# V and O stages of a recurrent block: where the weights' magnitudes are read, who subtracts the mean of y, how many x buffers the second pass of O has

## The edit

- The magnitudes have three buffers in V and in O's first pass, and a fourth of its own for O's second pass. V takes 80 units, in its first 58 steps (before: 92 in 64); O's first pass takes 32, one a step; O's second pass takes 16, one every second step in half 0 and one a step from step 33 on in half 1. Before, O took 36 in its first 28 steps.
- VectorE, not GpSimd, subtracts the mean of y (`less_mean`), the subtraction of a unit issued between the two products of the unit before it. The units that lie inside V begin one step later.
- In O's second pass the x tiles go through four buffers, two of them over `sumy` and `sumq`, in both halves. Tile 17 (tile 1 in half 1) waits for the last magnitude of the first pass, and the next two for the last unit of `norm`.
- The mean of w2 is finished later: after x tile 5, and its matmul at step 53 in place of 33. GpSimd loads the pieces of Wo right after V.

```diff
-ABS_V, ABS_O = 92, 36
+W1_EARLY = 28
+ABS_V, ABS_O, ABS_B = 80, 32, 16
-        ab = [at(f"ab{i}", 1024, F32, OXS + 8192 + 4096 * i) for i in range(2)]
+        ab = [at(f"ab{i}", 1024, F32, off) for i, off in enumerate((OXS + 8192, OXS + 12288, OTM, OST + 6144))]
+        def x_slot(i):
+            return i % 4 if i < 16 else (0, 1, 4, 5)[i % 4]
+        def xq_slot(i):
+            return (0, 1, 4, 5)[i % 4] if i < 8 else i % 2
+        def ab_slot(u):
+            return u % 128 % 3 if u % 128 < ABS_V + ABS_O else 3
...
             def load_x(i):
...
                 elif i == 17:
-                    b.wait_ge(S.sem, S.at("abs", 127))
+                    b.wait_ge(S.sem, S.at("abs", ABS_V + ABS_O - 1))
                 elif i >= 18:
-                    b.wait_ge(S.sem, S.at("xn", i - 2))
+                    b.wait_ge(V.sem, V.at("yg", 0, 3, 15))
...
             def load_abs(u):
-                if u >= 2:
-                    b.wait_ge(S.sem, S.at("abs", u - 2))
...
+                elif k == ABS_V + ABS_O:
+                    b.wait_ge(V.sem, V.at("yg", w, 3, 15))
+                elif k >= 3:
+                    b.wait_ge(S.sem, S.at("abs", u - (3 if k < ABS_V + ABS_O else 1)))
...
-                    for u in share(ABS_V, s, 64):
-                        load_abs(a + u)
+                    if s < 58:
+                        for u in share(ABS_V, s, 58):
+                            load_abs(a + u)
...
-                    for i in range(17, 32):
+                    for i in range(17, 20):
                         load_x(i)
+                    for t in range(ABS_B):
+                        load_abs(a + ABS_V + ABS_O + t)
+                        if 20 + t < 32:
+                            load_x(20 + t)
...
-            for i in range(7):
+            for i in range(4):
                 load_xq(i)
+            for t in range(ABS_B):
+                load_abs(128 + ABS_V + ABS_O + t)
+                if t % 3 == 2 and t < 12:
+                    load_xq(4 + t // 3)
...
# GpSimd
                     sums(hf, s)
-                    if s >= 55:
-                        centre(hf, s - 55)
-                for u in range(9, 64):
-                    centre(hf, u)
...
# VectorE
+            def less_mean(hf, u):
+                n, c = u // 16, u % 16
+                if u >= 3:
+                    b.wait_ge(V.sem, V.at("yg", hf, (u - 3) // 16, (u - 3) % 16))
+                b.wait_ge(V.sem, V.at("yrow", hf, n))
+                b.tensor_tensor(t1[u % 3][:, :], y_at(c, n), tok(sumy, n), ALU.subtract).then_inc(V.sem, V.up("nm", hf, u))
             def norm(hf, u):
-                b.wait_ge(G.sem, G.at("t1", hf, u))
                 if c == 0:
                     b.wait_ge(S.sem, S.at("yrs", hf, n))
-                own()
+                    less_mean(hf, u)
+                b.wait_ge(V.sem, V.at("nm", hf, u))
                 b.scalar_tensor_tensor(t1[u % 3][:, :], t1[u % 3][:, :], lng[:, c:c + 1], tok(sumq, n),
-                                       ALU.mult, ALU.mult).then_inc(V.sem, V.up())
+                                       ALU.mult, ALU.mult).then_inc(V.sem, V.up("nr", hf, u))
+                if c < 15:
+                    less_mean(hf, u + 1)
                 b.wait_ge(GI[i % 3].sem, GI[i % 3].at("g", hf, n, c // 2))
...
-                    if s in (54, 58, 62):
-                        y_rows(hf, (s - 54) // 4)
-                    if s >= 55:
-                        norm(hf, s - 55)
-                for u in range(9, 64):
-                    if u == 12:
+                    if s in (55, 59, 63):
+                        y_rows(hf, (s - 55) // 4)
+                    if s >= 56:
+                        norm(hf, s - 56)
+                for u in range(8, 64):
+                    if u == 14:
                         y_rows(hf, 3)
                     norm(hf, u)
...
-                    w_mean(1)
+                    b.wait_ge(S.sem, S.at("abs", 128 + ABS_V + ABS_O - 1))
                     for t in range(8):
...
+                        if t == 5:
+                            w_mean(1)
...
# ScalarE
+                    if hf == 0 and s >= 33 and s % 2 == 1:
+                        absmean(a + ABS_V + ABS_O + (s - 33) // 2)
+                    if hf == 1 and 33 <= s < 49:
+                        absmean(a + ABS_V + ABS_O + s - 33)
# TensorE
-                        if s == 33:
+                        if s == 53:
                             b.wait_ge(V.sem, V.at("wsum", 1))
```

More of the change, by code:

```diff
@@ L188, in _program @@
         qo = at("qo", 8192, BF16, OZ)
-        xs = [at(f"xs{i}", 2048, F32, off) for i, off in enumerate((OXS, OXS + 8192, OY + 49152, OY + 57344))]
+        xs = [at(f"xs{i}", 2048, F32, off) for i, off in enumerate((OXS, OXS + 8192, OY + 49152, OY + 57344,
+                                                                          OZ, OZ + 8192))]
         St = [at(f"St{i}", 512, F32, OXS + 2048 * i) for i in range(2)]
         ysq = [at(f"ysq{i}", 512, F32, OXS + 4096 + 2048 * i) for i in range(2)]
-        ab = [at(f"ab{i}", 1024, F32, OXS + 8192 + 4096 * i) for i in range(2)]
+        ab = [at(f"ab{i}", 1024, F32, off) for i, off in enumerate((OXS + 8192, OXS + 12288, OTM, OST + 6144))]
         bw = [at(f"bw{i}", 2048, F32, OXS + 8192 * i) for i in range(2)]
@@ L281, in _program @@
         CL = tally("consts_loaded")
-        XS = [tally(f"x_loaded{i}") for i in range(4)]
+        XS = [tally(f"x_loaded{i}") for i in range(6)]
         PF = [tally(f"pref_loaded{i}") for i in range(8)]
@@ L285, in _program @@
         WX = tally("wo_loaded")
-        AB = [tally(f"abs_loaded{i}") for i in range(2)]
+        AB = [tally(f"abs_loaded{i}") for i in range(4)]
         BW = [tally(f"bw_loaded{i}") for i in range(2)]
@@ L340, in load_x @@
             def load_x(i):
-                k = i % 4 if i < 16 else i % 2
-                if 4 <= i < 16:
+                k = x_slot(i)
+                if 4 <= i < 16 or i >= 20:
                     b.wait_ge(S.sem, S.at("xn", i - 4))
@@ L347, in load_x @@
                 elif i == 17:
-                    b.wait_ge(S.sem, S.at("abs", 127))
+                    b.wait_ge(S.sem, S.at("abs", ABS_V + ABS_O - 1))
                 elif i >= 18:
-                    b.wait_ge(S.sem, S.at("xn", i - 2))
+                    b.wait_ge(V.sem, V.at("yg", 0, 3, 15))
                 b.dma_start(out=xs[k][:, :], in_=x_d[128 * i:128 * i + 128, :]).then_inc(XS[k].sem, XS[k].up("x", i, k=16))
             def load_abs(u):
-                if u >= 2:
-                    b.wait_ge(S.sem, S.at("abs", u - 2))
-                if u < 2:
+                w, k = u // 128, u % 128
+                if k == 0 and w == 0:
                     b.wait_ge(T.sem, T.at("pz", NG_PREF - 1))
[L358 to L362, removed]
+                elif k == 0:
+                    b.wait_ge(V.sem, V.at("wc", W1_EARLY - 1, 1))
+                    b.wait_ge(T.sem, T.at("tr", 31, 1))
+                elif k == ABS_V + ABS_O:
+                    b.wait_ge(V.sem, V.at("yg", w, 3, 15))
+                elif k >= 3:
+                    b.wait_ge(S.sem, S.at("abs", u - (3 if k < ABS_V + ABS_O else 1)))
+                i = ab_slot(u)
+                b.dma_start(out=ab[i][:, :], in_=wb_d[w][k // 4, :, 1024 * (k % 4):1024 * (k % 4) + 1024]
+                            ).then_inc(AB[i].sem, AB[i].up("ab", u, k=16))
             def load_gate(hf, n, cc):
@@ L405, in sync @@
                         load_gate(hf, 1 + s // 8, s % 8)
-                    for u in share(ABS_O, s, 28) if s < 28 else ():
+                    for u in share(ABS_O, s, 32):
                         load_abs(a + ABS_V + u)
-                    if hf == 0 and s == 20:
+                    if hf == 0 and s == 0:
                         load_x(16)
                 if hf == 0:
-                    for i in range(17, 32):
+                    for i in range(17, 20):
                         load_x(i)
+                    for t in range(ABS_B):
+                        load_abs(a + ABS_V + ABS_O + t)
+                        if 20 + t < 32:
+                            load_x(20 + t)
             def load_xq(i):
-                k = i % 2
+                k = xq_slot(i)
                 if i == 0:
@@ L420, in load_xq @@
                 elif i == 1:
-                    b.wait_ge(S.sem, S.at("abs", 255))
+                    b.wait_ge(S.sem, S.at("abs", 128 + ABS_V + ABS_O - 1))
+                elif i < 4:
+                    b.wait_ge(V.sem, V.at("yg", 1, 3, 15))
                 else:
-                    b.wait_ge(V.sem, V.at("xq16", i - 2))
+                    b.wait_ge(V.sem, V.at("xq16", i - 4 if i < 10 else i - 2))
                 b.dma_start(out=xs[k][:, :], in_=x_d[128 * i:128 * i + 128, :]).then_inc(XS[k].sem, XS[k].up("xq", i, k=16))
@@ L437, in load_w1 @@
                 b.dma_start(out=wf[r % 8][:, :], in_=wq1_d[j, pi]).then_inc(RF[r % 8].sem, RF[r % 8].up("w", r, k=16))
-            for i in range(7):
```

(48 more changed lines are left out.)

## The computation

```python
xn = layernorm(x)                          # x: 2 x 16384 x 2048
q, v = xn @ Wq, xn @ Wv
states = scan(lambda p, vt: sigmoid(beta) * p + vt, v)     # over the tokens
y = layernorm(q * states) * ln_g + ln_b
s = (y * silu(xn @ Wg)) @ Wo
# bitlinear: rows scaled and rounded to int8; weights to -1, 0, 1 by
#   scale = 1 / clip(mean(abs(w)), 1e-5)
h = gelu(gelu(bitlinear(xn, w1)))          # w1: 8192 x 2048
g = silu(bitlinear(h, w2))                 # w2: 2048 x 8192
out = x + s * g
```

## Baseline

| | before |
|---|---|
| time, three runs | 5858.11, 6070.1, 6472.68 us (median 6070.1) |
| profiled execution | 5856.89 us; span of its slowest core 5855.1 us |
| spans of the 8 cores | 5823.6 to 5855.1 us, mean granted TensorE clock 0.954 to 0.957 |
| busy over the span | TensorE 90%, VectorE 50%, ScalarE 39%, GpSimd 19% |
| chain that ended last | TensorE 66%, DMA 13%, VectorE 8%, ScalarE 6% |
| of it, loads of `ab` (magnitudes) | 5% |
| load of one unit into `ab`, 512 KB, issue to landing | median 5.0 us, 256 of them |
| load of one tile of x, 1024 KB, issue to landing | median 7.4 us, 64 of them |

### Profiler output for the unedited kernel

The page is one execution under the profiler, slowest core; times in us unless marked ns, Lnnn a source line. Parts: engine busy times, 40 slices in busy tenths (PEclk is TensorE's granted clock), DMA queues, the critical chain, the costliest instruction groups (busy, mean ns, idle before and its releaser), DMA issues.

```text
span 5855.1 us, 80388 instructions; the slowest of 8 cores (5823.6 to 5855.1 us)
## 1 busy us (share of the span) xinstructions
PE 5288.9 (90%) x26296; PEld 2452.9 (42%) x26296; DVE 2934.7 (50%) x4333; ACT 2254.5 (39%) x3324; POOL 1133.8 (19%) x1508
## 2 busy tenths in 40 slices
PE   5888896578999955899999999998999999999998
PEld 3333342234444422344444444443454444544444
DVE  4334353753444637647667677676533333332331
ACT  4444344234111443346666566555421221212210
POOL 0111045420111554101111111111111111211111
PEclk9998898789999977999999999999999999999999
DMA  6787666664999766546666666688588887888876
GB/s 166 111 127 132 114 161 192 166 183 143 222 241 239 191 191 178 159 155 202 203 192 202 199 201 203 183 236 213 168 235 238 223 234 232 238 238 227 231 216 187
DMA packets 423015, 1137.82 MB, mean 194 GB/s; under 512 B 41680, under 2 KB 189136, under 8 KB 398032
## 3 DMA queue, kind: packets, MB, share of 16 engines
q1 hardware_dynamic: 171216, 704.78, 39.9%
q0 software_dynamic: 214528, 394.34, 31.3%
q10 hardware_dynamic: 36864, 33.57, 1.8%
HBM read 1057.02 MB, written 192.94 MB: 213 GB/s over the span
## 4 chain that ended last, share of the span: by engine, by line
PE 66%; DMA 13%; DVE 8%; issue 6%; ACT 6%; POOL 1%; ACTq 0%; DVEq 0%; SPq 0%; POOLq 0%
PE ps L1751 26%; PE ps L1685 21%; PE ps L1501 11%; DMA ab<-w 5%; PE ps L1558 3%; DMA wq<-qo 2%; DMA wq<-fo 2%; DVE t L894 2%; PE ps L1646 2%; ACT junk L1221 2%; DMA xs<-xr 1%; PE ps L1492 1%; DVE y L898 1%; ACT ab L1255 1%; DVE bst L725 1%
## 5 line engine op out<-in xcount | busy, mean ns | idle before, releaser
L1685 PE MATMUL ps<-wf,xset 128*128 128x512 fp8e4 x7168 | 1573.4, 382 | 38.9 <-DVE ps L992 25.9
L1751 PE MATMUL ps<-wf,sl 128*128 128x512 fp8e4 x7168 | 1583.8, 379 | 0.0
L1501 PE MATMUL ps<-xn,wr 128*128 128x512 bf16 x6144 | 1404.1, 391 | 133.2 <-ACT gst L1236 47.1
L1685 PEld LDWEIGHTS ps<-wf,xset 128*128 128x128 f16 x7168 | 702.4, 98 | 892.4 <-issue 70.7
L1751 PEld LDWEIGHTS ps<-wf,sl 128*128 128x128 f16 x7168 | 691.9, 98 | 792.9
L1501 PEld LDWEIGHTS ps<-xn,wr 128*128 128x128 bf16 x6144 | 610.5, 100 | 916.4 <-issue 249.7
L1359 ACT ACTIVATE g<-ps,E 128x512 f32<-128x512 f32 x512 | 347.3, 678 | 531.5 <-PE ps L1685 401.3
L584 POOL DMA_DIRECT2D hTM<-ht x256 | 142.7, 557 | 1551.6 <-ACT ht L1367 1492.3
L1447 ACT ACTIVATE sg<-ps,E 128x512 f32<-128x512 f32 x128 | 86.2, 687 | 922.2 <-PE ps L1751 877.8
L1255 ACT ACTIVATE ab<-ab 128x1024 f32<-128x1024 f32 x256 | 269.8, 1054 | 406.6 <-DMA ab<-w 398.1
L1386 ACT ACTIVATE sl<-ps 128x1024 f16<-128x1024 bf16 x256 | 260.2, 1023 | 368.5 <-PE ps L1646 368.5
(11 more groups left out here) (168 smaller groups left out, 4672.1 us busy)
## 6 DMA issues: line engine op xcount, KB each, us to landing
wf<-wq SPq DMA_DIRECT2D x672, 512.0 KB, 5.3
ab<-w SPq DMA_DIRECT2D x256, 512.0 KB, 5.0
fw<-w SPq DMA_DIRECT2D x72, 1024.0 KB, 11.4
xs<-xr SPq DMA_DIRECT2D x64, 1024.0 KB, 7.4
hTM<-ht POOLq DMA_DIRECT2D x256, 256.0 KB, 4.5
hs<-hTM POOLq DMA_DIRECT2D x128, 512.0 KB, 8.8
bw<-w SPq DMA_DIRECT2D x56, 1024.0 KB, 7.1
pf<-xpref POOLq DMA_DIRECT2D x96, 512.0 KB, 13.1
```

Of the source, the lines that this page charges most:

```text
L1501: mm = b.matmul(ps[bank][:, :], wr[r % 6][:, 128 * dc:128 * dc + 128], xn_at(dc, n), start=(dc == 0), stop=(dc == 15))
L1685: mm = b.matmul(bk(g, PROD_BANK[pi])[:, :], set_at(k, pi)[:, 256 * kc + 128 * g:256 * kc + 128 * g + 128], wf[r % 8][:, 512 * kc:512 * kc ...
L1751: mm = b.matmul(bk(g, PROD_BANK[pi])[:, :], a[:, 256 * kc + 128 * g:256 * kc + 128 * g + 128], wf[2 + r % 6][:, 512 * kk:512 * kk + 512], ...
```

## On the chip

Run time went down by 3.3%.

| | before | after |
|---|---|---|
| fastest run | 5858.11 us | 5662.12 us |
| profiled execution | 5856.89 us | 5675.2 us |
| ratio of the times | | 0.9667, 95% interval 0.9642 to 0.9691 |
| span, mean of the 8 cores of the profiled execution | 5837.9 us | 5656.9 us |

The kernel is 3.3% faster.

What follows compares the result with a forecast made beforehand. V was taken as bound by the magnitudes, not TensorE, and TensorE then as waiting for gated y. Gains of 104 + 80 + 20 less 25 make 179 us off 5,857: 5,680 us predicted, range 5,620 to 5,790.

Steps and rivals of the forecast that it cites:

- the sum of 179 us: Whole kernel: gains of 104 in V, 80 after V and 20 in O's second pass, less 25 lost in half 1.
- The main cause: V of both halves: bound by the magnitudes, not by TensorE; about 250 us a half, 104 us gained in all.
- TensorE's pace plus its waits for Wv: V with three buffers: it falls to this, about 250 us, 52 less per half.
- the 302 us: V before the change: 92 units at 3.3 us each make about 302 us a half.
- The unit's cost of 2.3 us with three buffers: V: three buffers give one unit per 2.3 us, so 80 units need 184 us.
- The second cause: After V, gated y: VectorE doing all three operations takes 171 us against 220; 40 us less per half, 80 in all.
- 220 and 171: Gated y after V: 64 units take 220 us before; 37 + 134 = 171 us with VectorE doing all three operations.
- O's second pass, half 0: Four x buffers bring it from 179 to about 155 us; x tile 17 waits for step 31's magnitudes; 20 us gained.
- O's second pass, half 1: Sixteen units through one buffer at 6.5 us: 104 us against TensorE's 64, less 14 of lead; 25 us lost.
- a stretch that the prediction said should keep its time: Everything outside V and O of both halves, which are roughly 1,200 us of 5,857, should keep its time.
- The rival: V: DMA engines, 0.67 busy, land units later; V stays nearly 300 us, single buffer costs 50: 5,830 us; no separate chance.

## Looking back

### Why the prediction's total was right, and which of its parts were not

The time of 5,680 us and the sum of 179 us were met (5,675 us profiled, 181 us by the spans). The sum was right by parts that offset each other: V gained more than was forecast (136 us for 104), and a stretch that was left out of the sum lost (15 us). That they cancelled was luck.

**The main cause.** Half of the forecast gain and more is V, where the magnitudes of the weights, read through two buffers and summed by ScalarE, set the pace of TensorE. That was right. V fell from 308.6 and 318.7 us to 241.4 and 250.1, 136 us together of the 181. The path is that ScalarE, waiting for loads, makes the squares of y late, GpSimd adds them up late, and TensorE stands for the sums: 51.7 and 53.0 us in the two halves before, 6.4 and 11.3 after. With the third buffer alone taken away V took 284.0 and 293.5 us again and TensorE stood 36.6 and 38.0 us for the sums, so the buffer is worth 86 us of the 136. The other 50 are not taken apart. With three buffers and all 92 units left in V, it took 258.0 and 270.7 us, so the 12 units are worth 38 us there, part of it a lower clock. TensorE is now busy 235 of 243 us in V of half 0 on one core.

**The size of V was off.** The prediction gave V about 250 us, 52 less per half, 104 in all. The step that failed is the term "TensorE's pace plus its waits for Wv": the waits for Wv (the weights of V) were taken to stay, but vanished in half 0 (14.7 us before) and fell to 5.8 us in half 1 (27.9 before; means of 8 cores), so V came to 241 and 250; and the 302 us taken for both halves before the change was 309 and 319. The unit's cost of 2.3 us with three buffers was not reached either, 2.8 us was the best seen (92 units in 256 us), but as TensorE needs no more than one per 3 us, nothing hung on it.

**The second cause, right in its kind and size.** The prediction read the long first product of `norm` on VectorE as an effect of the subtraction that GpSimd ran beside it. The reading holds: that product took 1.75 us beside a subtraction and 0.75 without, and VectorE doing all three gives a shorter unit. Forecast 80 us; the stretches from V's end to the last gated unit lost 77. From the first product to the last gated unit half 0 took 219 us before and 168 after on one core, where 220 and 171 were counted; back to back a unit takes 1.93 us in place of 2.72, and the waits for the gates and between groups bring the average near the 2.4 of the forecast. On one core each, TensorE's waits for the gated y fell from 50.9 us to 28.9 in half 0 up to the last gated unit. With the subtraction put back on GpSimd, in the order of before, the kernel took 107 us more: the first product was 1747 ns again. Of the 107, 82 lie between V's end and the last gated unit, close to the 77. V was 16 us longer in each half as well, with no longer waits for the sums but at a lower granted clock (0.92 in half 0), and why is open. Contention and the order of issue changed together: of the 0.79 us that a unit got shorter, 1.0 is contention and 0.47 the order, less the 0.68 of the subtraction that VectorE takes over.

**O's second pass, half 0.** Four x buffers were to gain 20 us, with x tile 17 as the brake, since its load waits for the last magnitude of the first pass; 12 were gained. TensorE stood 17.6 us for that tile (mean of 8 cores). With its load freed of that magnitude the wait fell to 3.0 us, but the stretch by only 7, as later tiles were waited for longer. So the brake was named rightly and is only part of what was missing.

**O's second pass, half 1.** The sixteen units that were moved here were to cost 25 us, as each waits for its own load through a single buffer; 26.7 were lost. With a second buffer for the same sixteen units the stretch went from 183.2 to 155.2 us.

**What was missed.** Q and G of half 1 got 15.4 us longer, a stretch that the prediction said should keep its time. The sixteen units of w1 that are read during O's second pass end so late that TensorE stands for the mean of w1: 9.3 us (mean of 8 cores), none before. With no units in the second pass, Q and G took 457.2 us, as before the change. The remaining 6 us are not steady: in five further kernels that keep those units the stretch took 462.8 to 469.3 us. Moving units into the second pass was, all told, a loss: with all 48 in the first pass, Q and G and the end of half 1 gave back 37 us, and the first passes took 14 more.

**The rival.** The strongest way to no gain was held to be the DMA engines: more loads in flight, each landing later, V still near 300 us. They did land each unit later, 6.2 us in V against 4.7, but carried 210 GB/s in place of 181, and 224 with 92 units in V. They were not the bound. The Trainium skill, "DMA: Bandwidth & Descriptors", section "Latency and other measured facts", has the latency of an access grow with the load; by that rule the later landing is what more loads in flight would do, and the trace shows no more than the two medians.

### What to carry to other kernels

A side job that waits for its own loads in the program of an engine costs nothing only while it has buffers enough: here the third buffer for a load of 5 us was worth 86 us in the stage that it bound, and the single buffer at another place cost 27. When two engines run side by side on short fp32 operations with both inputs in SBUF, look at the duration of the same form with and without the other one running; giving all of it to one engine can be faster. A stretch that grew need not have grown by waits: compare the engine's waits, its busy time and its granted clock before naming a cause. Work moved "late, where there is room" must be followed to whoever waits for its result: the room was there, but the mean was due at its end.

### What the runs showed of the hardware

- A VectorE product of 128x512 with two fp32 inputs in SBUF took 744 to 750 ns alone and 1747 ns when a GpSimd subtraction started within 0.06 us of it. The subtraction took 1.16 us in such pairs and with VectorE idle alike. Where it started 0.33 us into the product, the product took 0.75 us and the subtraction 1.44. The scan, with one input in PSUM, took 1280 ns before and after alike.
- With TensorE busy without a gap or nearly so, the granted clock was 1.00 in V of one kernel and 0.91 to 0.92 in the same windows of another with 12 more loads in V, between the levels of 1.2 and 2.4 GHz; V was 242 and 256 us long. DMA traffic alone does not set it: 1.00 was granted at 250 GB/s and 0.91 at 251. Nor does the code alone: with a V of the same instructions as the changed kernel's, V of half 0 took 251.5 us on one core, at 0.93 in its later parts, and 239.4 on another, at 0.99. What lowers it was not found.
- With three units in flight 512 KB landed in 5.6 to 6.2 us (medians in V of half 0), with two in 4.6 to 4.7.
